# Norms of a four-layer transformer: four batches at a time inside the attention loops, or sixteen at the end

## The chip, the cores and the metric

The kernel runs on one core of a Trainium2 chip. The metric is the device time of one execution in microseconds (us). Three runs of the kernel before gave 1161.4, 1167.65 and 1173.79 us; their median is 1167.65 us.

## The reference, cut to what matters

```python
x = x + xattn0(layernorm(x), ctx)   # 16 heads of 64, "wide"
x = x + moe0(layernorm(x))          # 8 experts, top 2, capacity 1.25
x = x + xattn1(layernorm(x), ctx)   # 16 heads of 64, "wide"
x = x + ffn1(layernorm(x))          # gated, dense
x = x + xattn2(layernorm(x), ctx)   # 16 heads of 8, "narrow"
x = x + moe2(layernorm(x))          # a shared expert and 8 routed, top 2
x = x + xattn3(layernorm(x), ctx)   # 16 heads of 8, masked, "narrow"
x = x + moe3(layernorm(x))          # a shared expert and 7 routed, top 1

def layernorm(x, eps=1e-05):
    m, v = mean(x), var(x)          # over the last axis, 128 wide
    return (x - m) / sqrt(v + eps)
```

`x` is 16 batches of 128 rows by 128 columns in fp32, `ctx` 16 batches of 77 rows by 96. Each sublayer works on a normalised `x`. This case is about the four norms that stand between an attention and the feed-forward part behind it.

## The kernel before, in words

All of `x` stays on the chip as `X`, 128 partitions by 16 batches of 128 columns (NB = 16), and its normalised copy as `XN` beside it. Each engine has its own program, written out by hand; the engines meet only at semaphores, and every engine works strictly in the order in which its program stands. There is no planner.

An attention is a loop over steps t in which every engine works on a batch or two. In the **wide** attentions (0 and 1; `dve_attention`, `pe_attention`, `act_attention`, `pool_attention`) VectorE's step t is: the softmax of batch t in two halves (`softmax`: maximum of each head, L1868, and the subtraction of it into `ZN`, L1870), the sum of the exponentials of the first half (`sums`, L1876 and L1877), the addition of batch t-2's attention output into `X` with its statistics (`add_y`, L1882 and L1884), and the sum of the second half. ScalarE takes the exponentials between (L1467), GpSimd multiplies by the reciprocal sums (L700), TensorE computes the next batch's scores (L921), which overwrite the banks that the softmax has read, turns the probabilities (L942) and weighs the values (L965). In attention 0 TensorE also computes rows of values for later batches (`value_step`, L892) up to step 10 or so. In attention 1 VectorE also adds the routed experts' rows (`combine`, L1889) and, at the end of steps 1, 5 and 9, normalises the four batches that the next steps need (`norm_group`, L1755 to L1785).

In the **narrow** attentions (2 and 3; `dve_narrow` and its counterparts) VectorE's step t is: the softmax of batch t (L1806, L1808), `add_y` of batch t-3 (L1822 to L1825), and the division by the sums of batch t-1 (`normalise`, L1813, L1814). A table `todo` adds, at some steps, `combine` and `norm_group` for the rows of the layer before; in attention 3 these stand at steps 0 to 9, the last `norm_group` at step 9. TensorE's step is `turn_p` (L1037), `turn_back`, `project`, the next scores (L1022, L1025), the values (L1050) and `turn_o` (L1069).

The statistics of the attention's output are taken batch by batch in `add_y` (`all_stats`). The rest of the norm is `norm_all`, called once behind each attention: it waits for all 16 statistics, aggregates them (16 small instructions, L1922), runs a chain of 11 dependent instructions on 128x16 numbers for 1/sqrt(v + eps) (L1928 to L1933: an integer guess and three Newton steps, each instruction waiting for the one before through `Chain.link`), and writes the 16 normalised batches (L1935), raising `xn_kept` once for each. TensorE's `turn_all` (L1107) waits for `xn_kept` batch by batch and turns `XN` into `xnT_all` through a ring of banks that ScalarE empties four batches at a time (`turned_all`). Behind it stand the router's logits (`pe_route`, L1123; attentions 0, 2 and 3) or the dense feed-forward (`pe_shared`; attention 1). What TensorE does between the end of an attention and `turn_all` differs: weights of attention 1 after attention 0 (`prepare_g`, L849 to L864), nine small turns after attention 1 (L1355, L1359), keys and values of attention 3 and the first turned weights after attention 2 (L1249, L1253, L1374), nothing after attention 3.

Of the kernel before, what the change touches and what calls it, by code (L numbers as in the profile page):

```python
# [5 lines left out]
I32 = mybir.dt.int32  # L6
# [3 lines left out]
ALU = mybir.AluOpType  # L10
# [4 lines left out]
NB = 16  # L15
D = 128
# [6 lines left out]
EPS = 1e-5  # L23
RSQRT_MAGIC = 1597463007.0
# [157 lines left out]
def build(nc, A, out, last_layer=8):  # L182
    ctx = ExitStack()
    with ctx:
# [24 lines left out]
        X = sb("X", [P, NT])  # L209
        XN = sb("XN", [P, NT])  # L210
# [29 lines left out]
        all_stats = sb("all_stats", [P, NB, 6])  # L240
# [1506 lines left out]
        def _(dve):  # L1747
# [38 lines left out]

            
            def dve_narrow(L):
                n, B = L.nar_n, L.n0
# [59 lines left out]
                for t in range(NB + 3):  # L1849
# [7 lines left out]
                    for part, about in todo.get(t, ()):  # L1857
                        part(*about)

            def dve_attention(L):  # L1860
# [39 lines left out]
                for t in range(NB + 2):  # L1900
# [8 lines left out]
                    if L.n > 0:  # L1909
# [5 lines left out]
                        if t % 4 == 1 and t + 3 < NB:  # L1915
                            norm_group(t + 3, 4, xn_ready)

            def norm_all(n):

                dve.wait_ge(stats_ready, NB * (n + 1))  # L1920
                for t in range(NB):
                    ins = v.bn_aggr(all_mv[:, t, :], all_stats[:, t, :])  # L1922
                    if t < NB - 1:
                        ins.then_inc(dve_step, 1)
                        c.n += 1
                    else:
                        c.link(ins)
                c.link(ts(all_ve[:, :], all_mv[:, :, 1], EPS, None, ALU.add))  # L1928
                c.link(ts(all_r[:, :].bitcast(I32), all_ve[:, :].bitcast(I32), -0.5, RSQRT_MAGIC, ALU.mult, ALU.add))
                for _ in range(3):  # L1930
                    c.link(stt(all_t[:, :], all_r[:, :], -0.5, all_r[:, :], ALU.mult, ALU.mult))
                    c.link(tt(all_t[:, :], all_t[:, :], all_ve[:, :], ALU.mult))
                    c.link(stt(all_r[:, :], all_t[:, :], 1.5, all_r[:, :], ALU.add, ALU.mult))  # L1933
                for t in range(NB):
                    ts(XN[:, t * D:(t + 1) * D], X[:, t * D:(t + 1) * D], all_mv[:, t, 0:1], all_r[:, t:t + 1],  # L1935
                       ALU.subtract, ALU.mult).then_inc(xn_kept, 1)

            def route(R, at):
                n = R.n
                norm_all(at)  # L1940
                dve.wait_ge(const_done, 1)
# [213 lines left out]
            if last_layer >= 4:  # L2155
                norm_all(1)
                dve_shared(SH1, n_xn if last_layer >= 5 else None)
# [43 lines left out]
```

## Time and profile before

| | |
|---|---|
| time, median of 3 runs | 1167.65 us (1161.4 to 1173.79) |
| the profiled execution: its own time, its span | 1176.05 us, 1174.3 us |
| mean granted TensorE clock | 0.889 |
| busy: TensorE, VectorE, ScalarE, GpSimd | 927.2, 567.4, 467.2, 348.9 us |
| attention 0, about | 68 to 209 us |
| attention 1, about | 362 to 523 us |
| attention 2, about | 577 to 680 us |
| attention 3, about | 912 to 1036 us |

The page's times are microseconds from the span's start. A busy share is an average over stages: TensorE is busy for 79% of the span, but in each attention another engine can end the waits. A row of the timeline says when an instruction (or a run of equal ones, xN) began, how long it took, on which engine and line of the kernel, and in brackets how long the engine had been idle before it and what released it. A row without a bracket began without a wait worth naming.

### The profile page before, as it was taken

Reading aid. Unit: us, or ns where it says so; the run is one execution under the profiler, and the core shown is the slowest. Engines: PE = TensorE matmul, PEld = TensorE weight load, DVE = VectorE, ACT = ScalarE, POOL = GpSimd, SP = SyncE. Lnnn points to the kernel's source line nnn. Section 1 sums busy time; section 2 is a strip of 40 time slices with the busy share of each in tenths; the row PEclk is TensorE's granted clock in tenths of the full one; section 3 lists DMA queues with packets and bytes.
Section 4 is the critical chain, followed back from the end, with each engine's and each line's share of the span. In section 5 each row is a group of like instructions: output and inputs, shape, how many; then the busy total and the mean of one; then the engine's idle time right before and its main releaser. Section 6 shows DMA issues by size and latency. Waiting matters only on the chain.

```text
span 1174.3 us, 16913 instructions
## 1 busy us (share of the span) xinstructions
PE 927.2 (79%) x5265; PEld 670.0 (57%) x5266; DVE 567.4 (48%) x1683; ACT 467.2 (40%) x1024; POOL 348.9 (30%) x441
## 2 busy tenths in 40 slices
PE   5989998898995678867789936949894788966870
PEld 4546676653584566654578825726663577844440
DVE  2236566600013676765677734013334788664331
ACT  4755544474633343333256614312331345521220
POOL 5012233073024554240023210731224443005125
PEclk8999999898997798998889976969997689979895
DMA  7634542116544142220000004311111100001112
GB/s 240 208 106 148 175 141 65 37 48 243 220 141 112 40 105 75 75 70 1 1 1 2 1 20 152 134 45 49 45 48 39 26 14 10 1 1 43 47 43 74
DMA packets 90270, 89.39 MB, mean 76 GB/s; under 512 B 10168, under 2 KB 77500, under 8 KB 87740
## 3 DMA queue, kind: packets, MB, share of 16 engines
q1 hardware_dynamic: 76675, 45.94, 13.4%
q0 software_dynamic: 9104, 21.25, 5.9%
q10 hardware_dynamic: 4424, 21.34, 4.8%
q8 instruction: 39, 0.64, 0.3%
q14 instruction: 28, 0.22, 0.1%
HBM read 50.01 MB, written 37.22 MB: 74 GB/s over the span
## 4 chain that ended last, share of the span: by engine, by line
PE 60%; DVE 13%; POOL 7%; ACT 6%; issue 6%; DMA 4%; ACTq 2%; SPq 1%; POOLq 0%; DVEq 0%
PE psum L892 6%; PE psum L905 6%; PE psum L1189 6%; PE psum L1050 5%; PE psum L965 5%; PE psum L921 4%; POOL rows L769 4%; PE psum L1206 4%; PE psum L1037 3%; PE psum L942 2%; PE psum L1197 2%; PE psum L1332 2%; POOL got L789 2%; PE psum L1025 2%; ACTq L1724 2%
## 5 line engine op out<-in xcount | busy, mean ns | idle before, releaser
L700 POOL TENSOR_TENSOR PN<-RA,rs_w 128x616 f32<-128x616 f32 x64 | 80.1, 1254 | 208.6 <-DVE rs_w L1877 208.3
L1406 ACT ACTIVATE RH<-psum 128x384 f32<-128x384 f32 (+6 forms) x236 | 103.1, 478 | 94.3 <-PE psum L1037 43.6
L769 POOL DMA_INDIRECT rows<-XN,to_row x80 | 77.0, 962 | 128.0 <-DVE texp L2042 104.6
L2104 DVE COPY RH<-psum 128x512 f32<-128x512 f32 (+1 forms) x62 | 37.0, 597 | 110.3 <-PE psum L1197 110.2
L921 PE MATMUL psum<-R,xnT 128*128 128x308 f32 x256 | 83.1, 464 | 8.5 <-DVE RA L1870 5.9
L892 PE MATMUL psum<-RH,CT 97*128 97x512 f32 (+1 forms) x160 | 83.0, 650 | 7.3 <-ACT RH L1406 3.5
L1050 PE MATMUL psum<-RH,R 128*72 128x128 f32 x640 | 84.4, 282 | 0.0
L1876 DVE TENSOR_REDUCE rs<-RA 128x8 f32<-128x616 f32 x64 | 50.4, 787 | 66.6 <-ACT RA L1467 66.6
L1406 ACT ACTIVATE R<-psum 128x385 f32<-128x385 f32 (+2 forms) x114 | 59.6, 528 | 49.1 <-issue 19.7
L796 POOL DMA_DIRECT2D outs<-row_out x62 | 33.6, 541 | 148.1 <-DVE row_out L2111 148.1
L1050 PEld LDWEIGHTS psum<-RH,R 128*72 128x72 f32 x640 | 77.0, 151 | 0.0
L1189 PE MATMUL psum<-R,mxT 128*128 x124 | 71.8, 663 | 6.7 <-DVE RH L2097 2.5
L727 POOL TENSOR_TENSOR R<-v_rows,rowmask 128x320 f32<-128x320 f32 x32 | 23.4, 735 | 168.7 <-PE psum L1050 151.5
L905 PE MATMUL psum<-CT,RM 96*128 96x385 f32 (+1 forms) x192 | 69.2, 521 | 1.7 <-ACT nwv L1406 1.7
L965 PEld LDWEIGHTS psum<-RP,RH 128*128 128x128 f32 x448 | 58.6, 205 | 19.5 <-issue 18.5
L921 PEld LDWEIGHTS psum<-R,xnT 128*128 128x128 f32 x256 | 50.5, 209 | 31.1 <-issue 18.2
L1868 DVE TENSOR_REDUCE mx<-psum 128x8 f32<-128x616 f32 x64 | 49.8, 778 | 35.4 <-PE psum L921 35.0
L965 PE MATMUL psum<-RP,RH 128*128 128x128 f32 x448 | 60.2, 290 | 8.4 <-issue 8.4
L1806 DVE TENSOR_REDUCE mx<-psum 128x8 f32<-128x616 f32 x64 | 50.8, 793 | 19.7 <-PE psum L1025 19.5
L1406 ACT ACTIVATE xnT<-psum 128x128 f32<-128x128 f32 x64 | 17.8, 280 | 105.0 <-PE psum L942 79.0
L1539 ACT ACTIVATE RA<-RA 128x616 f32<-128x616 f32 x64 | 45.7, 715 | 32.9 <-DVE RA L1808 32.2
L1206 PE MATMUL psum<-R,RH 128*128 x408 | 57.3, 279 | 1.3 <-DVE row_out L2111 1.2
(275 smaller groups left out, 1846.2 us busy)
## 6 DMA issues: line engine op xcount, KB each, us to landing
RP<-u SPq DMA_DIRECT2D x32, 576.0 KB, 4.2
u<-RV ACTq DMA_DIRECT2D x10, 1024.0 KB, 4.2
u<-RM ACTq DMA_DIRECT2D x8, 1024.0 KB, 4.9
RW<-in_L_ffn_w_dram SPq DMA_DIRECT2D x16, 256.0 KB, 3.0
R<-in_L_ffn_experts_w_dram SPq DMA_DIRECT2D x16, 256.0 KB, 3.1
outs<-row_out POOLq DMA_DIRECT2D x62, 64.0 KB, 1.8
rows<-zero_tile POOLq DMA_DIRECT2D x1, 2560.0 KB, 20.9
R<-in_L_ffn_Wl_ND2H_dram SPq DMA_DIRECT2D x1, 2048.0 KB, 9.7
```

The source lines that it names most:

```text
L700: g.tensor_tensor(by_key, z, spread(rs, 2, NK), ALU.mult).then_inc(pn_ready, 1)
L769: g.indirect_dma_start(R.rows[:, :], bass.IndirectOffsetOnAxis(ap=to_row[k][:, t:t + 1], axis=0), XN[:, t * D:(t + 1) * D], None).then_inc ...
L892: return mm(out_of[0:rows, :], CT[0:C + 1, c * P:c * P + rows], RH[0:C + 1, j * 512:(j + 1) * 512], start=True, stop=True)
L905: st.fill(mm(b[:, 0:(b1 - b0) * NK], MT[:, h, :], CT[0:C, b0 * NK:b1 * NK], start=True, stop=True))
L921: last = mm(bank[u][:, 0:QW], xnT[b % 2][:, :], T_all[:, b * KW + u * QW:b * KW + (u + 1) * QW], start=True, stop=True)
L965: last = mm(WY_BANK[:, 0:D], PTw[g][0:rows, k * P:(k + 1) * P], u_keys[i % URING][0:rows, ch * D:(ch + 1) * D], start=(ch == 0), stop=(ch ...
L1050: last = mm(bank[7][0:VW, half * P:(half + 1) * P], vbd_chunk(b, ch), PTn[g][:, i * P:(i + 1) * P], start=(ch % PER_HALF == 0), stop=(ch % ...
L1189: mm(h_bank[s % 2][0][:, :], mxT[s % 2][:, :], r.w1[:, ds(e * 512, 512)], start=True, stop=True).then_inc(m1_psum, 1)
L1206: last = mm(out_b[:, 0:D], hidT[s % 2][:, j, :], r.w2[:, ds(e * w + j * P, P)], start=(j == 0), stop=(j == nj - 1))
L1406: return a(o, i, ACT.Copy)
L1806: c.link(v.tensor_reduce(m, src, AX.X, ALU.max))
L1876: c.link(v.tensor_reduce(rs16[:, at], z, AX.X, ALU.add))
```

## The change

`norm_all` goes. Its work is cut into four calls of `norm_four(n, q)`, each for four batches: wait for the statistics of these (and all earlier) batches, four aggregations, the same chain of 11 dependent instructions on 128x4 numbers, four normalised batches. In the wide attentions the calls stand at the end of VectorE's steps t = 5, 9, 13 and 17, in the narrow ones at the end of steps 6, 10, 14 and 18; the last of each is the step that adds the last batch, so that it stands where `norm_all` stood. Attention 1's calls at steps 5 and 9 stand right behind that step's `norm_group`. Other engines' programs are unchanged, and no DMA is added, removed or moved.

```diff
+            def norm_four(n, q):
+
+                at = slice(4 * q, 4 * q + 4)
+                dve.wait_ge(stats_ready, NB * n + 4 * q + 4)
+                for t in range(4 * q, 4 * q + 4):
+                    ins = v.bn_aggr(all_mv[:, t, :], all_stats[:, t, :])
+                    if t < 4 * q + 3:
+                        ins.then_inc(dve_step, 1)
+                        c.n += 1
+                    else:
+                        c.link(ins)
+                ve, r, w = all_ve[:, at], all_r[:, at], all_t[:, at]
+                c.link(ts(ve, all_mv[:, at, 1], EPS, None, ALU.add))
+                c.link(ts(r.bitcast(I32), ve.bitcast(I32), -0.5, RSQRT_MAGIC, ALU.mult, ALU.add))
+                for _ in range(3):
+                    c.link(stt(w, r, -0.5, r, ALU.mult, ALU.mult))
+                    c.link(tt(w, w, ve, ALU.mult))
+                    c.link(stt(r, w, 1.5, r, ALU.add, ALU.mult))
+                for t in range(4 * q, 4 * q + 4):
+                    ts(XN[:, t * D:(t + 1) * D], X[:, t * D:(t + 1) * D], all_mv[:, t, 0:1], all_r[:, t:t + 1],
+                       ALU.subtract, ALU.mult).then_inc(xn_kept, 1)
...
@@ dve_narrow, the last lines of step t
                     for part, about in todo.get(t, ()):
                         part(*about)
+                    if t % 4 == 2 and t >= 6:
+                        norm_four(L.n, (t - 6) // 4)
...
@@ dve_attention, the last lines of step t
                         if t % 4 == 1 and t + 3 < NB:
                             norm_group(t + 3, 4, xn_ready)
-
-            def norm_all(n):
-
-                dve.wait_ge(stats_ready, NB * (n + 1))
-                for t in range(NB):
-                    ins = v.bn_aggr(all_mv[:, t, :], all_stats[:, t, :])
...
+                    if t % 4 == 1 and t >= 5:
+                        norm_four(L.n, (t - 5) // 4)
 
             def route(R, at):
                 n = R.n
-                norm_all(at)
...
             if last_layer >= 4:
-                norm_all(1)
                 dve_shared(SH1, n_xn if last_layer >= 5 else None)
```

## Rows read from the trace of the kernel before

**Rows 1.** The page: busy time by engine, and the chain that ended last, by engine.
```profile
PE 927.2 (79%) x5265; PEld 670.0 (57%) x5266; DVE 567.4 (48%) x1683; ACT 467.2 (40%) x1024; POOL 348.9 (30%) x441
PE 60%; DVE 13%; POOL 7%; ACT 6%; issue 6%; DMA 4%; ACTq 2%; SPq 1%; POOLq 0%; DVEq 0%
```

**Rows 2.** Timeline (start us, us, engine, line, what, count, idle before), end of attention 1.
```profile
523.09 1.17 DVE L1922 BATCH_NORM_AGGREGATE all_mv<-all_stats 128x2 f32<-128x6 f32 x16
...
525.06 3.33 POOL L719 TENSOR_TENSOR RP<-RM,slotmask 128x308 f32<-128x308 f32 x5
...
525.82 0.62 DVE L1931 SCALAR_TENSOR_TENSOR all_t<-all_r 128x16 f32<-128x16 f32 x1
...
529.84 4.56 DVE L1935 TENSOR_SCALAR XN<-X,all_mv,all_r 128x128 f32<-128x128 f32 x16
...
530.69 4.24 PE L1114 MATMUL psum<-ident,XN 128*128 128x128 f32 x16 [6.71 <-DVE XN L1935]
```

**Rows 3.** Timeline, end of attention 3.
```profile
1039.43 4.19 DVE L1935 TENSOR_SCALAR XN<-X,all_mv,all_r 128x128 f32<-128x128 f32 x16
1039.92 4.09 PE L1114 MATMUL psum<-ident,XN 128*128 128x128 f32 x16 [4.74 <-DVE XN L1935]
```

**Rows 4.** Timeline, end of attention 0.
```profile
214.40 2.44 PE L1114 MATMUL psum<-ident,XN 128*128 128x128 f32 x16 [0.68 <-ACT RM L1406]
```

**Rows 5.** Timeline, behind attention 2: weights turned ahead of the norm.
```profile
709.02 3.84 PE L1374 MATMUL psum<-ident,R 128*128 128x128 f32 x16 [21.28 <-DMA R<-in_L_ffn_experts_w_dram]
```

**Rows 6.** Timeline, attention 1: statistics of three steps, and the norm_group of step 5.
```profile
432.54 0.30 DVE L1884 BATCH_NORM_STATS2 all_stats<-X 128x6 f32<-128x128 f32 x1
...
433.96 0.87 DVE L1759 BATCH_NORM_STATS2 g_stats<-X 128x6 f32<-128x128 f32 x4
...
434.94 0.37 DVE L1767 BATCH_NORM_AGGREGATE g_mv<-g_stats 128x2 f32<-128x6 f32 x4
...
438.56 0.79 DVE L1868 TENSOR_REDUCE mx<-psum 128x8 f32<-128x616 f32 x1
...
452.57 0.29 DVE L1884 BATCH_NORM_STATS2 all_stats<-X 128x6 f32<-128x128 f32 x1
...
460.53 0.29 DVE L1884 BATCH_NORM_STATS2 all_stats<-X 128x6 f32<-128x128 f32 x1
```

**Rows 7.** Timeline, attention 0, around the ends of steps 5 and 13.
```profile
123.07 1.26 POOL L700 TENSOR_TENSOR PN<-RA,rs_w 128x616 f32<-128x616 f32 x1 [1.22 <-DVE rs_w L1877]
...
123.69 0.80 DVE L1870 TENSOR_TENSOR RA<-psum,mx 128x616 f32<-128x616 f32 x1
...
126.79 1.20 PE L921 MATMUL psum<-R,xnT 128*128 128x308 f32 x4
...
188.40 0.80 DVE L1870 TENSOR_TENSOR RA<-psum,mx 128x616 f32<-128x616 f32 x1
...
190.89 2.24 PE L921 MATMUL psum<-R,xnT 128*128 128x308 f32 x8
```

**Rows 8.** Timeline, attention 2: the first softmax instruction of a plain step.
```profile
625.34 0.80 DVE L1806 TENSOR_REDUCE mx<-psum 128x8 f32<-128x616 f32 x1 [0.51 <-PE psum L1025]
```

**Rows 9.** Timeline, attention 3: TensorE's last turn of a step, five times.
```profile
969.29 0.30 PE L1069 MATMUL psum<-ident,RH 128*128 128x128 f32 x1 [2.69 <-ACT qT L1406]
...
981.09 0.27 PE L1069 MATMUL psum<-ident,RH 128*128 128x128 f32 x1
...
987.04 0.27 PE L1069 MATMUL psum<-ident,RH 128*128 128x128 f32 x1
...
995.83 0.41 PE L1069 MATMUL psum<-ident,RH 128*128 128x128 f32 x1 [2.67 <-ACT qT L1406]
...
1004.60 0.27 PE L1069 MATMUL psum<-ident,RH 128*128 128x128 f32 x1
```

**Rows 10.** Windows: from:to, length, busy of PE, PEld, DVE, ACT, POOL, clock, DMA, GB/s.
```profile
970.00:976.00 6.00, 6.00 (x57) 4.99 (x56) 5.72 (x17) 3.60 (x10) 1.09 (x2) 1.00 0.07 18
...
996.00:1000.00 4.00, 4.00 (x25) 2.77 (x24) 1.41 (x6) 1.45 (x3) 0.00 (x0) 0.50 0.00 0
```

More of the change, by code:

```diff
@@ L1916, in dve_attention @@
                             norm_group(t + 3, 4, xn_ready)
-            def norm_all(n):
-                dve.wait_ge(stats_ready, NB * (n + 1))
-                for t in range(NB):
-                    ins = v.bn_aggr(all_mv[:, t, :], all_stats[:, t, :])
[L1923 to L1936, printed above, removed]
+                    if t % 4 == 1 and t >= 5:
+                        norm_four(L.n, (t - 5) // 4)
             def route(R, at):
                 n = R.n
-                norm_all(at)
                 dve.wait_ge(const_done, 1)
```

## The prediction, made before the changed kernel was run

> **What bounds the kernel now.** I read the page first. TensorE is busy for 79% of the span and VectorE for 48%, and the chain that ended last runs 60% over TensorE, 13% over VectorE [rows 1]. So VectorE looks half idle. The change touches five kinds of places only, so I then read the timeline there: the ends of the four attentions, and the steps into which the new calls go.
>
> Behind attention 1 TensorE has nothing to do until the first normalised batch: it sits idle for 6.71 us, and turns its 16 batches at VectorE's pace [rows 2]. Behind attention 3 it is the same, 4.74 us [rows 3]. Behind attention 0 its turns wait for ScalarE's copies of the prepared weights, not for the norm [rows 4]. Behind attention 2 it comes to its turns only after a wait of 21.28 us for other weights, whose end at 709 us is long after the norm [rows 5]. So two of the four norms stand on the path.
>
> Inside the attentions no engine has much slack. VectorE, ScalarE and TensorE form a ring: the subtraction of the maximum (L1870, L1808) frees TensorE's score banks and feeds ScalarE's exponentials. What VectorE is given between two softmaxes delays the ring once it is longer than the little time that it was ahead. Attention 1 already shows the price: its steps take 7.96 us (452.57 to 460.53), but from 432.54 to 452.57, over two steps with one `norm_group` of 4.60 us (433.96 to 438.56), they take 20.03, which is 4.11 more than 15.92 [rows 6]. Attention 3 shows it too: a step takes 5.95 us (981.09 to 987.04); the step with a `norm_group` takes 8.79, 2.84 more, and the one behind it 8.77, 2.82 more [rows 9], as TensorE then runs at a granted clock of 0.50, its lower level of 1.2 GHz [rows 10].
>
> **The change, part by part.**
>
> *Removed at the ends.* Of 16 aggregations (1.17 us, rows 2) four stay: 0.8 us less. The chain keeps its 11 instructions. Of 16 normalised batches (4.19 us, rows 3) four stay: 3.1 us less. Behind attention 3 that is 3.9, and TensorE turns its first twelve batches in the wait: I take **-4.0**. Behind attention 1 the chain runs beside GpSimd's L719 (five in 3.33 us), and its instructions take 0.62 us in place of 0.17 to 0.22 [rows 2]: one of VectorE's for each of GpSimd's. Started 0.8 us earlier, more of the chain is through before 525.06, and 12 batches of the 4.56 us go: between 4.0 and 6.5 less; **-5.9**. Behind attention 0, 0 to 0.2: **0**; cover is ScalarE's copies, and were it gone 3.9 would be won. Behind attention 2: **0**, cover is the 21.28 us. Sum -9.9.
>
> *Added in the loops.* Of the sixteen calls twelve lie inside the loops, three in each attention, and four at the ends. The length of one is that of a `norm_group` from its aggregations on, which has the same instructions on the same sizes: 434.94 to 438.56, **3.62 us** [rows 6]. The wait for statistics is for batches added in that step or before, so nothing is waited for. Queued behind it on VectorE is the next batch's softmax, for which ScalarE and TensorE wait. By place:
>
> - Attention 0, steps 5 and 9: the first half of the next softmax is done at 123.69+0.80 = 124.49, TensorE's scores that need it begin at 126.79 [rows 7]: 2.30 of cover, 1.3 left. Twice: 2.6.
> - Attentions 0 and 1, step 13: 189.20 against 190.89, 1.69 of cover [rows 7], less for the second half: between 1.9 and 2.4; 2.1. Twice: 4.2.
> - Attention 1, steps 5 and 9: behind a `norm_group` of 4.60 that has eaten the cover [rows 6]: 3.6 in full. Twice: 7.2.
> - Attention 2, steps 6, 10, 14: VectorE waited 0.51 us for TensorE in a plain step [rows 8], so at most 3.1; attention 3's `norm_group` lost 4.60-2.84 = 1.76 of its length [rows 9], so at least 1.9. Nearer the upper end, for these steps are shorter: 2.5. Three times: 7.5.
> - Attention 3: step 14 by that same row 3.62-1.76 = 1.9. Step 6 also does two `combine`s, which use the cover up: 1.9 to 3.6, I take 3.5. Step 10 is the one that TensorE spends at the half clock, 2.82 us longer, which covers the rest: 0. Sum 5.4.
>
> 26.9 us. Besides, in the four wide places without a `norm_group` ahead (attention 0 three times, attention 1 step 13), GpSimd's L700 runs over the first microsecond of the call, to 123.07+1.26 = 124.33 [rows 7], and the chain would begin near 123.3. No row shows a two-input instruction on SBUF under L700; under L719 it waits it out [rows 2]. So 0 to 1.0 each; by the nearest row, 0.7: +2.8. The Trainium skill (GPSIMD Engine Reference, Key points) says that GpSimd shares its SBUF interfaces with VectorE and contends with instructions that have two SBUF inputs or a 2-port mode; by that rule it would be the whole 1.0, and the sum 1.2 more. Stalls together: **+29.7**; with every bound at its lower end 2.6+3.8+7.2+5.7+3.8 = 23.1, at its upper 2.6+4.8+7.2+9.3+5.5+4.0 = 33.4.
>
> *The clock.* A stalled TensorE can fall to half clock. A gap of 2.67 us was followed by 0.50 and a step 2.82 us longer, one of 2.69 by 1.00 and nothing [rows 9, 10]. Of the new stalls five are of such a size in narrow attentions, two in wide (where the 4.11 of rows 6, less a first stall of some 2.3, leave 1.8 at most). So 0 to 5x2.8+2x1.8 = 17.6; half of the narrow ones at 2.8: **+7**.
>
> Sum: 29.7+7-9.9 = +26.8, on the profiled execution's own 1176.05: 1202.9. That execution lies 8.4 above the median of the runs, so on 1167.65: **1194 us**.
>
> **Rivals.**
>
> *Stalls without the clock.* The gaps stay too small: +19.8, 1187 us. For it: the 2.69 us gap at 1.00 and most new gaps shorter than that. Against: the equal gap that fell. The Trainium skill (TensorE: Matmul & The Clock Gate, Why this matters for your kernels) warns of the longer idle gaps between bursts of matmuls; by it alone this rival holds.
>
> *The clock falls at every stall*: +29.7+17.6-9.9, 1205 us. For it: rows 6 and one of two in rows 9.
>
> *The ring catches up.* A late softmax is made up in the following steps, so that a call costs about half: +15-9.9, 1173 us. For it: TensorE still has the batch before to turn and weigh meanwhile. Against: behind the disturbed steps of attention 1 comes one of exactly 7.96 [rows 6].
>
> *The loops absorb the calls* (the other side). Place: VectorE's waits in each step. Price: 12 calls of 3.62 us are 43 us, against 607 idle. If they all fit, the ends' -9.9 is all that is left, 1157.8 us; with the freed turns at full clock 2 less. It decides at 9.9/12 = 0.8 us of stall per call: below it the change is faster. For it: 48% busy [rows 1]. Against: the cover of 2.30, 1.69 and 0.51 [rows 7, 8] is shorter than 3.62 each time.
>
> That the change does not do what it says (turns not begun earlier) is ruled out behind attention 3, where nothing stands between the last addition and the turns; it is the reading already taken behind attentions 0 and 2.
>
> **The numbers.** The measured runs lie 1% apart, so within 1% is what can't be told from no change. Chances: forecast (some clock falls) 0.50; no clock 0.18; clock everywhere 0.12; catching up 0.13; absorbed 0.07. Slower by over 1% (above 1179.3) are the first three and a small part of the fourth: 0.82. Within 1%: 0.14. Faster: 0.04. Range: the lower ends of stalls and clock, 23.1+0-10.7 = +12.4, are 1180, less the 6 us by which the lowest run lies under the median 1174; the upper ends 33.4+17.6-8.0 are +43, 1211. Absorbed and the edges of the others stay outside: 1175 to 1210.
>
> **What would show it.** Right: `turn_all` behind attention 1 over some 6 us after the last addition and not 12, behind attention 3 over 4 us earlier against it; no change in what stands behind attentions 0 and 2; new idle rows of TensorE (L921, L1069) right behind the new calls, at the sizes above; spacings of the statistics (L1884, L1825) longer by 1.3 to 3.6 at those steps and nowhere else, with L1037 and L1025 at double length where the clock fell; a call 3.6 us long, 4.3 where it meets L700. Wrong, if the steps with a call are as long as the others, or if steps behind them are shorter than 7.96 (wide) and 5.95 (narrow): then the cover was larger than I read it.

## The result, and the profile after

The change makes the kernel slower: 1204.6 us median (1202.44 to 1210.42, six runs) against 1170.91 us (1161.4 to 1177.93, six runs). The ratio is 1.0295, 95% interval 1.024 to 1.035, or +28 to +41 us. The forecast was 1194 us in a range of 1175 to 1210, slower with 0.82.

The profiled execution took 1202.44 us, its span is 1200.8 us and the mean granted clock 0.884. Of the page, the busy times by engine, the chain that ended last, and the group of TensorE's wide scores (busy, mean ns | idle before, and what ended it):

```profile
PE 934.5 (78%) x5265; PEld 676.1 (56%) x5266; DVE 590.4 (49%) x1815; ACT 466.6 (39%) x1024; POOL 348.8 (29%) x441
PE 55%; DVE 18%; issue 7%; ACT 6%; POOL 6%; DMA 5%; ACTq 2%; SPq 1%; POOLq 0%; DVEq 0%
L921 PE MATMUL psum<-R,xnT 128*128 128x308 f32 x256 | 88.1, 487 | 26.9 <-DVE RA L1894 24.4
```

Against [rows 1] VectorE has 132 instructions and 23 us of work more. That is still only 49% of the span, but its share of the chain went from 13 to 18%. TensorE idles 24.4 us ahead of the scores for VectorE's subtraction L1894 (L1870 in the kernel before; VectorE's lines are numbered anew in the kernel after).

**Where the time went.** The best ruler is the start of each batch's statistics, one instruction per batch and step. The table sums the sixteen per attention, for the two profiled executions. (In the kernel before, TensorE's first turn for attention 3 stands at 903 us and its first softmax at 911; the 912 of the table ahead is the latter.)

| stretch (us) | before | after | difference |
|---|---|---|---|
| start to first statistics of attention 0 | 94.05 | 89.90 | -4.2 |
| attention 0, first to last statistics | 114.38 | 127.66 | +13.3 |
| from there to attention 1 | 200.22 | 197.59 | -2.6 |
| attention 1 | 114.11 | 125.50 | +11.4 |
| from there to attention 2 | 83.62 | 82.09 | -1.5 |
| attention 2 | 72.94 | 80.44 | +7.5 |
| from there to attention 3 | 262.92 | 262.72 | -0.2 |
| attention 3 | 93.37 | 98.53 | +5.2 |
| from there to the end of the span | 138.69 | 136.37 | -2.3 |

The loops lost 37.3 us and the ends gave back 4.0. The row "start" holds no norm that moved, and "from there to attention 1" holds only attention 0's. Both vary by themselves: over the fourteen kernels profiled for this study they lie between 89.2 and 95.5 and between 193.6 and 200.2, whether attention 0's norm was moved or not. Without those two the difference is +33.3, close to the +34 of the timed runs. The loops vary too where nothing was changed in them: attention 1's between 112.4 and 114.1, attention 3's between 92.7 and 98.0. So a loop's difference between two single executions is good to a microsecond or two, and in attention 3 to a few; the spacings at the steps with a call are firmer.

**A call in the wide loop.** The timeline of attention 0, end of step 5:

```profile
118.76 0.33 DVE L1793 BATCH_NORM_AGGREGATE all_mv<-all_stats 128x2 f32<-128x6 f32 x4
118.92 1.26 POOL L700 TENSOR_TENSOR PN<-RA,rs_w 128x616 f32<-128x616 f32 x1 [1.21 <-DVE rs_w L1901]
119.13 1.08 DVE L1800 TENSOR_SCALAR all_ve<-all_mv 128x4 f32<-128x4 f32 x1
120.25 0.17 DVE L1801 TENSOR_SCALAR all_r<-all_ve 128x4 int32<-128x4 int32 x1
...
122.22 1.11 DVE L1807 TENSOR_SCALAR XN<-X,all_mv,all_r 128x128 f32<-128x128 f32 x4
123.25 0.79 DVE L1892 TENSOR_REDUCE mx<-psum 128x8 f32<-128x616 f32 x1
...
125.02 2.39 PE L921 MATMUL psum<-R,xnT 128*128 128x308 f32 x4 [2.21 <-DVE RA L1894]
```

The call runs from 118.76 to 123.25, 4.49 us. Its first chain instruction takes 1.08 us where the next takes 0.17: it stands until GpSimd's L700 ends at 120.18. The next softmax is late and TensorE stops for 2.21 us. Then its four score matmuls take 2.39 us, not 1.20 [rows 7]. The windows say why (the columns are those of rows 10: length, busy time of the five engines, then the granted clock):

```profile
121.00:125.00 4.00, 1.44 (x12) 0.96 (x10) 3.72 (x14) 2.28 (x7) 0.00 (x0) 0.94 0.55 160
125.00:129.00 4.00, 3.98 (x7) 2.27 (x8) 2.73 (x6) 0.62 (x1) 1.24 (x1) 0.50 0.00 0
```

The granted clock is 0.50, the lower level of 1.2 GHz, right behind the pause.

**The ends.** Behind attention 1 (timeline of the kernel after):

```profile
540.35 2.02 POOL L736 MEMSET R<- 128x2295 f32 x1 [3.97 <-PE psum L965]
...
541.39 1.00 DVE L1800 TENSOR_SCALAR all_ve<-all_mv 128x4 f32<-128x4 f32 x1
541.71 1.47 PE L1114 MATMUL psum<-ident,XN 128*128 128x128 f32 x12
...
542.95 3.33 POOL L719 TENSOR_TENSOR RP<-RM,slotmask 128x308 f32<-128x308 f32 x5
...
544.36 0.62 DVE L1804 TENSOR_TENSOR all_t<-all_t,all_ve 128x4 f32<-128x4 f32 x1
...
548.59 1.15 PE L1114 MATMUL psum<-ident,XN 128*128 128x128 f32 x4 [5.41 <-DVE XN L1807]
550.42 2.07 PE L1136 MATMUL psum<-RA,RW 128*128 128x512 f32 x2 [0.69 <-ACT RA L1406]
```

Against [rows 2]: twelve batches are turned at once, the last four 9.1 us after the last statistics (540.65) in place of 12.2. Yet the chain is as slow as before, and has moved under GpSimd's memset besides: the four aggregations are over 0.8 us sooner than sixteen were, but the chain's first instruction then stands until the memset ends. The chain is over 7.07 us after the last statistics, where before it was over after 7.08 (529.84 less 522.76). The 3.1 us come from the twelve batches that no longer have to be written there, and from nothing else.

And the feed-forward's first matmuls take 2.07 us a pair; in the kernel before the first pair took 1.13. A window and a row of the kernel before:

```profile
528.00:532.00 4.00, 1.31 (x6) 1.03 (x6) 3.89 (x10) 0.12 (x1) 2.46 (x4) 0.53 0.00 0
```

```profile
535.61 1.13 PE L1136 MATMUL psum<-RA,RW 128*128 128x512 f32 x2 [0.69 <-ACT RA L1406]
```

The lower clock is there in both kernels (0.53 from 528 to 532 us before, 0.50 from 550 to 554 after). Before, it lay over turns that were bound by VectorE anyway, and from 536 on the clock was 1.00; now it lies over dense matmuls.

Behind attention 3 (timeline and a window of the kernel after, then a row of the kernel before):

```profile
1067.83 1.00 PE L1114 MATMUL psum<-ident,XN 128*128 128x128 f32 x4 [1.93 <-DVE XN L1807]
1068.67 5.62 PE L1123 MATMUL psum<-wr,RA 128*128 128x8 f32 x32
```

```profile
1070.00:1072.00 2.00, 2.00 (x11) 2.00 (x11) 0.00 (x0) 0.00 (x0) 0.00 (x0) 0.50 0.00 0
```

```profile
1043.85 3.88 PE L1123 MATMUL psum<-wr,RA 128*128 128x8 f32 x32
```

Against [rows 3] the last four turns come 4.0 us sooner after the last addition. The router's matmuls then take 5.62 us in place of 3.88.

### The profile page after: what moved, and what is told of

Same layout as the page of the kernel before. It is cut to its first block, busy times and chain, and to the rows that moved or that the text cites. A ratio compares the mean times of both kernels' runs of the same rounds, so it can differ in the third digit from the quotient of the medians.

```text
span 1200.8 us, 17045 instructions
## 1 busy us (share of the span) xinstructions
PE 934.5 (78%) x5265; PEld 676.1 (56%) x5266; DVE 590.4 (49%) x1815; ACT 466.6 (39%) x1024; POOL 348.8 (29%) x441
## 4 chain that ended last, share of the span: by engine, by line
PE 55%; DVE 18%; issue 7%; ACT 6%; POOL 6%; DMA 5%; ACTq 2%; SPq 1%; POOLq 0%; DVEq 0%
PE psum L905 6%; PE psum L1189 5%; PE psum L921 5%; PE psum L892 5%; PE psum L965 4%; PE psum L1050 4%; POOL rows L769 4%; PE psum L1206 4%; PE psum L1037 3%; PE psum L942 2%; PE psum L1332 2%; PE psum L1197 2%; POOL got L789 2%; ACTq L1724 2%; PE psum L1319 2%
## 5 line engine op out<-in xcount | busy, mean ns | idle before, releaser
L700 POOL TENSOR_TENSOR PN<-RA,rs_w 128x616 f32<-128x616 f32 x64 | 80.1, 1253 | 229.2 <-DVE rs_w L1901 228.8
L921 PE MATMUL psum<-R,xnT 128*128 128x308 f32 x256 | 88.1, 487 | 26.9 <-DVE RA L1894 24.4
L892 PE MATMUL psum<-RH,CT 97*128 97x512 f32 (+1 forms) x160 | 80.5, 630 | 5.1 <-ACT RH L1406 2.0
L921 PEld LDWEIGHTS psum<-R,xnT 128*128 128x128 f32 x256 | 53.2, 219 | 52.2 <-issue 39.9
L1037 PE MATMUL psum<-ident,RA 128*128 128x128 f32 x320 | 53.7, 304 | 9.5 <-ACT RA L1539 9.5
```

What stands on the lines that cost most here:

```text
L700: g.tensor_tensor(by_key, z, spread(rs, 2, NK), ALU.mult).then_inc(pn_ready, 1)
L892: return mm(out_of[0:rows, :], CT[0:C + 1, c * P:c * P + rows], RH[0:C + 1, j * 512:(j + 1) * 512], start=True, stop=True)
L921: last = mm(bank[u][:, 0:QW], xnT[b % 2][:, :], T_all[:, b * KW + u * QW:b * KW + (u + 1) * QW], start=True, stop=True)
L1037: last = tp(bank[4 + m % 2][:, i * P:(i + 1) * P], ZN[b % 2][:, at:at + P], ident[:, :])
```

## The experiments

Where a kernel below has a ratio, it was timed in 4 to 10 executions beside the kernel before. The kernels of the doses, of GpSimd held back and of TensorE kept busy (e5, e7, e8, e9, e10) ran once each and are read by their rows.

**One attention at a time (e1_attn0 to e4_attn3).** Four kernels, each with the calls in one attention and `norm_all` in the other three.

```diff
-                    if t % 4 == 1 and t >= 5:
+                    if t % 4 == 1 and t >= 5 and L.n in BY_FOUR:
                         norm_four(L.n, (t - 5) // 4)
...
+                if at not in BY_FOUR:
+                    norm_all(at)
```

> Only attention 0 has the norm in fours; the other three keep the sixteen at the end. Nothing is to be won behind attention 0, so this is the bare price of three calls in the wide loop. My theory (a call longer than VectorE's lead of about 2.3 us stalls the ring, and the stall is never made up; the clock adds to it): +10 to +14 us against the kernel before, the spacing of the statistics at steps 5, 9 and 13 longer by 2.3, 2.3 and 2.9 us, and one step behind some of them longer again by 1 to 3 us at half clock. Rival, the ring catches up: +4 to +7, with shorter steps behind. Rival, the loop absorbs the calls: 0.

> Only attention 1 has the norm in fours. My theory: the loop loses 3.6 + 3.6 + 2.9 us and some 1 us of clock, the end gives back about 3 us of turning and loses 1.5 of it to the half clock in the shared MLP: +8 to +10 us. By the prediction's own price of the end (-5.9) it would be +4 to +5. Rival, absorbed: -3 to -6.

> Only attention 2 has the norm in fours. Nothing is to be won behind it, since TensorE waits there for weights. My theory: three stalls of 2.4 to 2.8 us in the loop, +7 to +8 us. Rival: the loop's lateness is swallowed by the wait of some 20 us for weights by DMA behind the attention, since the weights are fetched by a queue that does not wait for VectorE: 0 to +2 us, and the wait in front of L1374 shorter by as much.

> Only attention 3 has the norm in fours. My theory: +5 us in the loop, -2.3 at its end (4.0 less turning, 1.7 of it given back in the router's matmuls at half clock): +2 to +4 us. By the prediction's price of the end: +1. Rival, absorbed: -2 to -4. If the four runs together come to +25 to +35 the attentions are independent of each other; if clearly less than the whole change's, one of them passes its delay on.

| calls only in | ratio (95%) | in us | that attention's loop, by its trace | its end |
|---|---|---|---|---|
| attention 0 | 1.0120 (1.0067 to 1.0173) | +14.0 | 127.70, +13.3 | |
| attention 1 | 1.0129 (1.0077 to 1.0182) | +15.1 | 125.36, +11.3 | -1.6 |
| attention 2 | 1.0084 (1.0048 to 1.0121) | +9.8 | 80.44, +7.5 | 0 |
| attention 3 | 1.0049 (1.0012 to 1.0086) | +5.7 | 99.79, +6.4 | -2.4 |

Every interval lies above 1: each attention costs time by itself, so "absorbed" is out. Attentions 1 and 3 came out above what was expected of them (+8 to +10 and +2 to +4), and so did the sum of the four (+25 to +35). The spacings of the statistics repeat those of the whole change almost to the hundredth (attention 0: 10.98, 12.03, 10.97, 9.39, 9.91 and 7.62 us against 10.98, 12.01, 10.96, 9.39, 9.92 and 7.61). The timed sum, +45, is above the whole change's +34, but each of the four has an interval of 4 to 6 us either way, some 11 for their sum, so that the two can't be told apart. Attention 3 is the least certain, as its loop ran from 92.7 to 98.0 us in kernels where it was left alone.

The rival for attention 2 was that its lateness would vanish in the 21 us for which TensorE waits for weights behind it. The timeline of that kernel:

```profile
692.21 19.61 ACTq L1725 DMA_DIRECT2D v_rows<-RV  x24
711.87 2.06 ACT L1407 ACTIVATE R<-psum 128x512 f32<-128x512 f32 x4 [19.68 <-issue]
715.44 3.94 PE L1375 MATMUL psum<-ident,R 128*128 128x128 f32 x16 [21.23 <-DMA R<-in_L_ffn_experts_w_dram]
```

The wait is as long as in [rows 5] (21.28), only later, and the stretch to attention 3 is 262.87 us against 262.92. The two rows above it say what it is made of. From 692.21 on ScalarE issues 24 DMAs of its own (`v_rows`, for attention 3), which takes it 19.61 us; only then does it copy the turned weights out of their banks, and only with that does SyncE issue the next weights, at 712.49, which TensorE has at 715.44. So what the profile calls a wait for a DMA is for the most part ScalarE's time at issuing. All of it comes behind the attention's end and moves with it. The kernel before has the same (19.60 us from 685.76 on). No run here tried to move these DMAs.

**A measured dose (e5_dose, e9_dose_two).** To read VectorE's lead directly, work that nothing needs was put at the ends of single steps of the kernel before, in three lengths.

```diff
+                    if L.n == 2:
+                        dose({6: 3, 9: 6, 12: 12}.get(t, 0))
+
+            def dose(k):
+                for _ in range(k):
+                    used = filled_in.pop()
+                    v.tensor_reduce(dose_out[:, used:used + 1], ident[:, :], AX.X, ALU.max)
...
+                    if L.n == 0:
+                        dose({3: 6, 6: 12, 9: 18}.get(t, 0))
```

> The kernel before, with work added that nothing needs: short one-input reductions on VectorE at the ends of some steps, in groups of three lengths. Attention 0: 6, 12 and 18 of them at steps 3, 6 and 9; attention 2: 3, 6 and 12 at steps 6, 9 and 12. Each should take about 0.2 us, so 1.2, 2.4, 3.6 us and 0.6, 1.2, 2.4 us. My theory (a fixed lead, then one for one, and no part of it paid for GpSimd since these have one input): attention 0's step longer by 0, about 0.1 to 0.4, and about 1.3 to 1.6 us; attention 2's by 0.1, 0.7 and 1.9 us, with some 0.6 of the last given back in the next step. Rival, the loop absorbs up to VectorE's idle time of the step (2.7 us in attention 0): 0, 0, 0.9. Rival, no lead at all: the full lengths. The clock: if it falls for the length of TensorE's gap alone, the step behind the 3.6 us of attention 0 is longer by 1 to 3 us and no other; if it falls by place, those behind steps 3 or 6 too.

The second kernel differs in the instruction alone, which has two inputs:

```diff
-                    v.tensor_reduce(dose_out[:, used:used + 1], ident[:, :], AX.X, ALU.max)
+                    c.link(tt(dose_out[:, 0:4], ident[:, 0:4], ident[:, 4:8], ALU.add))
```

> The added work of e5_dose with one thing changed: each added instruction has two inputs in SBUF (128x4, each waiting for the one before, as in the norm's chain) in place of one input. Numbers and places are those of e5_dose, and an instruction takes some 0.2 us with its wait, so without GpSimd the lengths are 1.2, 2.4, 3.6 us in attention 0 and 0.6, 1.2, 2.4 in attention 2. My theory (the first of them waits until GpSimd's L700 is over, some 0.9 us): in attention 0 steps 3, 6 and 9 come to 2.1, 3.3 and 4.5 us and the spacings are longer by 0, 0.9 to 1.1 and 2.1 to 2.4, and behind the last, where TensorE's gap is then some 2.2 us, the clock falls as behind the norm's call and the next step is longer by 0.9 to 3.3 us. In attention 2 nothing changes against e5_dose (0 net for the first two, about 1.05 for the third) unless GpSimd's L719 or L727 is running. Rival (the extra microsecond of the norm's call has another cause than GpSimd): the spacings of e5_dose, 0, 0 and 1.26.

Timeline of the one-input kernel in attention 0, and TensorE's first scores behind the longest dose:

```profile
101.52 1.20 DVE L1867 TENSOR_REDUCE dose_out<-ident 128x1 f32<-128x128 f32 x6
128.12 2.36 DVE L1867 TENSOR_REDUCE dose_out<-ident 128x1 f32<-128x128 f32 x12
155.29 3.52 DVE L1867 TENSOR_REDUCE dose_out<-ident 128x1 f32<-128x128 f32 x18
...
160.50 1.27 PE L923 MATMUL psum<-R,xnT 128*128 128x308 f32 x4 [1.17 <-DVE RA L1879]
```

The same of the two-input kernel, and the window behind its longest dose:

```profile
105.93 2.00 DVE L1866 TENSOR_TENSOR dose_out<-ident 128x4 f32<-128x4 f32 x6
132.53 3.18 DVE L1866 TENSOR_TENSOR dose_out<-ident 128x4 f32<-128x4 f32 x12
160.32 4.37 DVE L1866 TENSOR_TENSOR dose_out<-ident 128x4 f32<-128x4 f32 x18
...
166.50 1.27 PE L923 MATMUL psum<-R,xnT 128*128 128x308 f32 x4 [2.15 <-DVE RA L1878]
```

```profile
168.00:172.00 4.00, 4.00 (x8) 2.05 (x7) 2.77 (x7) 1.20 (x2) 1.69 (x2) 0.58 0.00 0
```

- Lead in attention 0: doses of 1.20 and 2.36 us cost nothing, 3.52 us cost 1.26 in its step. So some 2.3 us are free, the rest is paid one for one (the two-input doses below would put it at 2.1 to 2.6).
- GpSimd: the two-input doses are 0.80, 0.82 and 0.85 us longer, and cost 0, 0.6 (over two steps, where 0.9 to 1.1 was expected) and 2.24 us. The one-input reductions are not held at all, though L700 begins at the same moment.
- Attention 2: 1.2 us lengthened its step by 0.56, and the next was 0.55 shorter: net nothing. 2.36 us cost 1.72 and gave back 0.67. So the narrow ring does catch up, by up to 0.67 us in the step behind; together with what the step itself hides, about 1.3 us are free.
- Clock: a pause of 1.17 us left it at 1.00 (from 160 to 168 us) and the step behind at 7.92 us (7.76 without a dose); one of 2.15 us, in the same place of nearly the same kernel, was followed by 0.58 and 9.61 us.

**The same work in another place (e6_gaps).** The narrow attentions are those of the kernel before. In the wide ones each call is cut into two halves that stand between the softmax and the first `sums`, where VectorE waits for ScalarE.

```diff
                         softmax(t, 1)
+                        if t >= 6 and t % 4 > 1:
+                            dve.wait_ge(stats_ready, NB * L.n + 4 * ((t - 6) // 4) + 4)
+                            half_norm(L.n, (t - 6) // 4, t % 4 - 2)
                         sums(t, 0)
```

> The wide attentions (0 and 1) alone have the norm in fours, and each of the three calls in a loop is cut into two halves of some 1.9 us, placed in the steps t = 6 and 7, 10 and 11, 14 and 15 where VectorE waits for ScalarE's exponentials, ahead of the first sums, and not at the end of a step. The narrow attentions are those of the kernel before. VectorE waits there for 2.71 us in attention 0 and 1.99 in attention 1. My theory (what counts is where the call stands against VectorE's waits, not how much it is): no stall in attention 0, 0 to 0.3 us for each half in attention 1, so the spacings of the statistics are those of the kernel before, and with attention 1's end 1.5 to 3 us shorter the time is -4 to 0 us. Rival (the ring has no room for VectorE's work anywhere): each half costs as much as half a call at the end, +15 to +20.

Timeline, VectorE in attention 0 (a plain step, then one with a half of 2.0 us from 125.89 on), and behind attention 1's `norm_group`:

```profile
119.43 0.80 DVE L1923 TENSOR_REDUCE rs<-RA 128x8 f32<-128x616 f32 x1 [2.60 <-ACT RA L1468]
...
128.18 0.80 DVE L1923 TENSOR_REDUCE rs<-RA 128x8 f32<-128x616 f32 x1 [0.34 <-ACT RA L1468]
...
438.24 0.80 DVE L1923 TENSOR_REDUCE rs<-RA 128x8 f32<-128x616 f32 x1
```

In attention 0 the halves at steps 6, 7, 10 and 11 fill the wait and cost nothing: the spacings are 8.75, 8.67, 8.74 and 7.70 us against 8.67, 8.74, 8.66 and 7.76. At steps 14 and 15 they cost 0.65, and the two spacings behind are 0.97 longer: 1.6 in all. Attention 1 missed my 0 to 0.3: the half right behind the `norm_group` costs 2.0 each time (12.32 us for 10.32), since that step has no wait left. Overall the ratio is 1.0025 (0.9993 to 1.0057), +3 us, where -4 to 0 was expected. The rival, no room for VectorE anywhere, asked for +15 to +20 and is out: the same work costs +29 in these two attentions at the ends of the steps (+14.0 and +15.1 in the table above), and +3 here. What a piece costs is decided by its place, and by its length against the wait that stands there.

**GpSimd held back (e7_pool_later).** The kernel before, with one wait ahead of GpSimd's work for attention 2:

```diff
+                pool.wait_ge(xn_kept, 2 * NB)
                 narrow_head(ATT[2])
```

> The kernel before, with GpSimd held back at one place: it begins on the blocks of attention 2 (L719, L736 and L727) only when the norm behind attention 1 has been written. My theory (VectorE's two-input instructions wait out GpSimd's, one for one): the chain's instructions take 0.2 us in place of 0.62, the turning behind attention 1 is over 4 to 5 us sooner after the last statistics (12.2 to about 8 us). Rival (VectorE is slowed by something else, as by the semaphores' traffic): 12.2 us as before. And if GpSimd's work, begun 8 us later, is late for attention 2, the gain is lost again at its first scores.

Timeline behind attention 1, last statistics at 520.14:

```profile
523.55 0.18 DVE L1933 TENSOR_TENSOR all_t<-all_t,all_ve 128x16 f32<-128x16 f32 x1
...
524.46 4.23 PE L1115 MATMUL psum<-ident,XN 128*128 128x128 f32 x16 [3.10 <-DVE XN L1936]
528.22 2.01 POOL L736 MEMSET R<- 128x2295 f32 x1 [12.46 <-DVE XN L1936]
```

The chain is back at 0.17 and 0.18 us per instruction, the turns are over 8.55 us after the statistics in place of 12.17, and the stretch to attention 2 is 79.99 us against 83.62. So 3.6 us are kept, and GpSimd's later start costs nothing. This one wait gives more than twice the 1.5 us that the whole change gave at this place, and some 60% of the 5.9 that the prediction hoped for.

**TensorE kept busy (e8_warm, e10_warm2).** The whole change, with needless turns between the 12th and the 13th, first 16 and 7, then 45 and 15, as many as the pause holds.

```diff
+                        if t == 12:
+                            for _ in range({1: 16, 3: 7}.get(n, 0)):
+                                tp(b[:, 0:P], ident[:, :], ident[:, :])
                         pe.wait_ge(xn_kept, NB * n + t + 1)
```

> The whole change, with work for TensorE that nothing needs: between the 12th and the 13th turn behind attention 1 it turns the identity 16 times, behind attention 3 7 times, into a bank that is overwritten right after. My theory (the half clock that begins in these waits is what the dense matmuls behind them pay): behind attention 1 the first four pairs of L1136 and L1137 take 1.02 us each in place of 2.07, 1.92, 1.32 and 1.02, so -2 to -2.5 us; behind attention 3 L1123's 32 take some 3.6 in place of 5.6, so -1.8. In the loops the spacings stay those of the change. Rival (the clock falls for another reason than the pause): no difference.

> The whole change with more needless turns of the identity between the 12th and the 13th turn: 45 behind attention 1, 15 behind attention 3, which at the 0.12 us that each took in e8_warm cover 5.4 of the 5.5 us and 1.8 of the 1.9 us of the wait. In e8_warm a gap of 3.58 us was left behind attention 1 and 1.07 behind attention 3, and the half clock came all the same. My theory, narrowed: the pause must be gone, not shortened; then the first pair of L1136 behind attention 1 takes 1.0 to 1.1 us (2.07 with the gap). Behind attention 3 I expect no more than half of the two microseconds, as the clock fell there even with 1.07 us of gap, and the pauses of the attention's last steps stand before it. Rival (the clock falls by what the loop did before, not by this pause): 2.07 and 5.3 to 5.6 us as before.

Timeline of the first, behind attention 1 and behind attention 3:

```profile
545.37 1.91 PE L1115 MATMUL psum<-ident 128*128 128x128 f32 x16
550.85 1.25 PE L1117 MATMUL psum<-ident,XN 128*128 128x128 f32 x4 [3.58 <-DVE XN L1810]
552.78 2.07 PE L1139 MATMUL psum<-RA,RW 128*128 128x512 f32 x2 [0.69 <-ACT RA L1409]
...
1071.07 5.25 PE L1126 MATMUL psum<-wr,RA 128*128 128x8 f32 x30
```

Of the second:

```profile
550.22 5.08 PE L1115 MATMUL psum<-ident 128*128 128x128 f32 x45
555.71 1.10 PE L1117 MATMUL psum<-ident,XN 128*128 128x128 f32 x4 [0.41 <-DVE XN L1810]
557.50 1.12 PE L1139 MATMUL psum<-RA,RW 128*128 128x512 f32 x2 [0.69 <-ACT RA L1409]
...
1072.46 3.64 PE L1126 MATMUL psum<-wr,RA 128*128 128x8 f32 x32
```

The first kernel missed my forecast: a pause shortened from 5.4 to 3.6 us brings the same 2.07. With the pause filled, both places run at full clock, behind attention 3 too, where I had expected at most half of it. The stretches to attention 2 and to the end of the span are then 78.59 and 133.79 us, against 82.09 and 136.37 in the kernel after: 3.5 and 2.6 us less. Both single times (1204.9 and 1203.68 us) are those of the change within its spread. The rival, a clock set by what the loop did before, is out at these two places. The loops stay as they were, but the price of the same stall of 2.3 us in attention 0 differs from run to run: the step behind the call at step 5 took 12.01, 12.03, 10.58 and 11.96 us in the four kernels that have it.

**A version that beats both (e11_tail, e12_tail_warm).** Attentions 0 and 2 keep the kernel before. In 1 and 3 the norm is cut into pieces of about 1 us that go into VectorE's waits of the last steps, the larger ones behind the last softmax, and two batches are left for the end. GpSimd is held back as above. The core of attention 1's part, without the waits for the statistics; attention 3 has the like at steps 10 to 17:

```diff
+                        if L.n == 1 and t == 12:
+                            aggregate(*range(10))
+                        elif L.n == 1 and t == 13:
+                            newton(0, 10, 2)
+                        elif L.n == 1 and t == 14:
+                            newton(0, 10, 1)
+                            write(0, 2)
+                        elif L.n == 1 and t == 15:
+                            write(2, 6)
                         sums(t, 0)
...
+                        if t == 15:
+                            aggregate(*range(10, 14))
+                            newton(10, 14, 3)
+                        elif t == 16:
+                            write(6, 14)
...
-                norm_all(1)
+                norm_from(1, 14, 14)
```

> A version meant to beat both. Attentions 0 and 2 keep the sixteen at the end. In attention 1 the norm of batches 0 to 9 is cut into pieces of 1.1 to 1.2 us in VectorE's waits for the exponentials at steps 12 to 15, that of batches 10 to 13 stands behind steps 15 and 16, where no softmax follows and VectorE waits about 3 us each time, and only the last two are normed at the end. In attention 3 batches 0 to 7 are done in pieces of 0.6 to 1.0 us at steps 10 to 15, 8 to 13 in the wait of 3.24 us at step 16, two at the end. GpSimd begins on attention 2's blocks after the norm, as in e7_pool_later. My theory: no spacing longer by over 0.3 us, the turns behind attention 1 over 5.5 to 7 us after the last statistics in place of 12.2, behind attention 3 over 5 to 6 us in place of 8.4; sum -6 to -10 us, ratio 0.992 to 0.995. Rival (any work given to VectorE in the loops stalls them): steps 10 to 15 of both attentions together 5 to 8 us longer, ratio 0.998 to 1.002. Rival (TensorE, quick and then idle, is slow behind it): half clock in L1136 or L1123 gives back 2 to 4 us.

Timeline behind attention 1 (last statistics at 518.44) and behind attention 3, and a window between:

```profile
519.50 1.69 PE L1115 MATMUL psum<-ident,XN 128*128 128x128 f32 x14
...
521.63 0.59 PE L1115 MATMUL psum<-ident,XN 128*128 128x128 f32 x2 [0.43 <-DVE XN L1811]
522.90 1.12 PE L1137 MATMUL psum<-RA,RW 128*128 128x512 f32 x2 [0.69 <-ACT RA L1407]
...
1025.57 0.73 PE L1115 MATMUL psum<-ident,XN 128*128 128x128 f32 x2 [2.21 <-DVE XN L1811]
1026.10 6.83 PE L1124 MATMUL psum<-wr,RA 128*128 128x8 f32 x32
```

```profile
1022.00:1024.00 2.00, 1.36 (x6) 0.75 (x5) 1.79 (x12) 1.22 (x3) 0.00 (x0) 0.50 0.05 12
```

1159.01 us median against 1170.99, ratio 0.9912 (0.9881 to 0.9943): some 10 us faster than the kernel before, and so faster than the change too. Behind attention 1 the turns are over 3.8 us after the last statistics, better than my 5.5 to 7, and the loop is 0.6 us longer. I had expected no spacing longer by over 0.3 us; the one at step 16 is 1.25 longer (5.77 for 4.52), of which the next gives back 0.8. The stretch to attention 2 is 73.17 us against 83.62; holding GpSimd back alone brought 79.99 (e7), so about a third of the 10 us there is due to that wait and the rest to the norm in pieces. Attention 3's turns are 3 us sooner too, and all of it is paid back: at half clock from 1022 on, L1124 takes 6.83 us, and the stretch to the end of the span is 138.54 against 138.69. So the last kernel fills attention 3's pauses, the short ones of its last steps too:

```diff
+                    if L.n == 3 and b == NB - 1:
+                        keep_on(5)
...
+                        if n == 3 and t == 14:
+                            for _ in range(17):
+                                tp(b[:, 3 * P:4 * P], ident[:, :], ident[:, :])
```

> e11_tail with needless turns of the identity on TensorE at attention 3's end: 5, 4 and 3 of them in the short waits of the last steps (0.63, 0.46 and 0.38 us in e11_tail), 17 in the wait of 2.21 us between the 14th and the 15th turn. In e11_tail the clock was at 0.50 from about 1022 us on, and L1124, the router's matmuls, took 6.2 us there (3.6 to 3.9 at full clock). My theory (pauses bring the half clock, and it is paid by the dense matmuls behind): L1124 at 3.6 to 3.9 us, so 2.3 to 2.6 us less than e11_tail, ratio to the kernel before 0.988 to 0.990; the timed difference to e11_tail is smaller than its interval, so the row of L1124 decides. Rival (the short pauses of the last steps, which stay in part, are enough): L1124 at 5 us or more, no gain.

```profile
1026.44 3.70 PE L1137 MATMUL psum<-wr,RA 128*128 128x8 f32 x32
```

3.70 us in the timeline in place of 6.83, and the stretch to the end is 135.6 us, 2.9 less. Timed: 1160.27 us median, ratio 0.9897 (0.9849 to 0.9945). The medians of the two don't tell them apart, as expected; the row does.

## Why the prediction was right or wrong, step by step

The verdict, the cause and the size of the loops' loss came as argued: the calls stall the ring at the steps where they stand. Three terms were mis-sized or misplaced.

| step of the prediction | forecast | measured, profile to profile |
|---|---|---|
| attention 0, steps 5 and 9, stall each with L700's share | 2.0 | 2.31, 2.30 |
| attention 0, step 13 | 2.8 | 2.91 |
| attention 1, steps 5, 9, 13 | 3.6, 3.6, 2.8 | 3.60, 3.60, 2.90 |
| attention 2, three calls | 7.5 | 7.5 |
| attention 3, steps 6, 10, 14, each with the step behind it | 3.5, 0, 1.9 | 3.5, 0.2, 2.4 |
| clock | +7, in the narrow attentions | +8.3: 5.8 in attention 0, 1.3 in attention 1, 1.2 behind attention 3's last call; and -2.1 in attention 3's first steps, ahead of any call |
| end of attention 1 | -5.9 | -1.5 |
| end of attention 3 | -4.0 | -2.3 |
| ends of attentions 0 and 2 | 0 | attention 2 -0.2; attention 0 not separable from its stretch's spread |

- **The end of attention 1 is the step that failed.** The working said that more of the chain would be through before L719. It started 0.8 us earlier and met the memset L736 instead (1.00 us for one instruction), its next ones stood under L719 as before, and it was over no sooner: 3.1 us of turning saved, not 5.9. Of these about 1.5 were paid back in the feed-forward, whose first pairs ran at half clock; the working did not count that at all.
- **The end of attention 3** was right in its turning (4.0) and short of the same term: 1.7 us came back in L1123. The half clock comes behind the pause, so what stands behind it must be named in the working; [rows 9, 10] had already shown that order.
- **The clock** had the right size in the wrong place. I budgeted half of the narrow stalls, and attention 2's three stalls brought none; attention 0, to which the upper bound alone gave something, took 5.8. The 2.1 us that attention 3's first steps gave back belong to no call, for these steps took the shorter or the longer time in kernels with and without calls there. The length of the pause alone does not decide where the clock falls. Timeline and window of attention 2 in the kernel after, behind the call at step 6:

```profile
647.49 0.30 PE L1069 MATMUL psum<-ident,RH 128*128 128x128 f32 x1 [2.31 <-ACT qT L1532]
```

```profile
646.00:648.00 2.00, 0.51 (x4) 0.52 (x5) 1.97 (x4) 1.41 (x4) 1.07 (x3) 1.00 0.02 4
```

  A pause of 2.31 us there is followed by full clock (1.00 from 648 to 652 too), and so are attention 2's other two, of 2.31 and 2.38. All three of attention 0 (2.21, 2.22, 2.83) are followed by half.
- **L700's share** was taken at 0.7 and is 0.87 (a call of 4.49 us against one of 3.62). The held instruction stood for the whole of what was left of L700 (L1800 ends at 120.21, L700 at 120.18). By the rule that the prediction takes from the Trainium skill (GPSIMD Engine Reference, Key points) it was to be the whole, and the trace agrees. The held instruction was the chain's first, which has one tensor input, not two as I wrote.
- **Attention 2** has a larger lead than the 0.51 us of [rows 8], about 1.3, half of it as a shorter step behind (4.77 us, not 5.43). The prediction named a shorter step as a sign that it had misread the cover, and there it had. The value taken, 2.5 a call, stood between the bounds and held (2.35, 2.36, 2.8).
- **The base.** The prediction set 1167.65 for the kernel before; with six runs it is 1170.91. Of the 10.6 us between 1194 and 1204.6 that is 3.3, and the ends are 6 more.
- **The rivals**: "absorbed" and "the ring catches up" fell in the wide attentions; the second is true in the narrow ones by 0.66 us a call. "The clock at every stall" fell in attention 2, "stalls without the clock" in attention 0.

That the profiled difference, +26.4, nearly equals the sum forecast, +26.8, is luck: 6.8 us less in two stretches that vary by as much without the change, and 2.1 less in attention 3's first steps, stand against the ends' shortfall of 6 and what the calls and the clock cost above their forecast.

What stays open: why the same pause, behind attention 0's call at step 5, is followed by a step that is 1.8 us longer in one run and 3.3 in others (10.58 and 12.01 against 8.74), and why pauses of attention 2, as long as those of attention 0, leave the clock alone. No run filled the pauses inside the loops.

## What to carry to other kernels

An engine that is half idle has room only where its own waits are: the same four-batch norm costs 2.3 to 3.6 us at the end of a step, ahead of the instruction that releases the ring, and, in two halves, nothing in attention 0's waits of about 2.6 us at steps 6 to 11. Where the wait had already been used up, behind attention 1's `norm_group`, a half of it cost 2.0. So cut a step's extra work to the size of that wait, or put it where the ring has run out. And before you shorten what TensorE waits for, look at what stands behind the wait: the half clock that can follow it was free over small turns bound by VectorE, and cost about the double over dense matmuls (2.07 us for 1.13, 6.83 for 3.70).

## What the runs showed of the hardware

- A single small instruction of VectorE can stand for a whole one of GpSimd: 1.08 us in place of 0.17 under L700, 1.00 under the memset L736. Reductions beside the same L700 lost nothing (1.20, 2.36 and 3.52 us for 6, 12 and 18). The Trainium skill (SBUF — State Buffer, Who interferes with whom) has this pattern: `tensor_scalar` can run in a 2-port mode and then waits for whatever GpSimd instruction holds the shared pair, a reduction never does, and an instruction with two SBUF inputs waits only for a GpSimd instruction that reads SBUF. The first two are what the rows show, the memset included, since L1800 is a `tensor_scalar`; that a memset leaves two-input instructions alone no run here shows.
- TensorE's clock fell behind pauses of 2.15 and 2.21 us in attention 0 and behind one of 1.86 in attention 3 (from 1055.21 on in the kernel after: 0.59 and 0.56 in the windows from 1056 to 1060), and not behind one of 1.17 in attention 0, nor behind one of 2.31 in attention 2. Shortening a pause from 5.4 to 3.6 us changed nothing, filling it to 0.41 kept the clock. Turns of the identity, 0.11 to 0.12 us each, were enough for that.
- Issuing 24 DMAs kept ScalarE for 19.6 us, and TensorE's wait of 21 us, which the profile puts down to a transfer, is for the most part that. Such a wait is no slack for what comes before it if it starts only when that is over: with attention 2's calls it came later with the loop, which was 7.5 us longer, and kept its length.
